# Another order of the same instructions on all five engines of an attention and channel-mix layer

**Profile.** The page is one execution under the profiler, slowest core; times in us unless marked ns, Lnnn a source line. Parts: engine busy times, 40 slices in busy tenths (PEclk is TensorE's granted clock), DMA queues, the critical chain, the costliest instruction groups (busy, mean ns, idle before and its releaser), DMA issues.

```text
span 1840.1 us, 38678 instructions
## 1 busy us (share of the span) xinstructions
PE 1743.8 (95%) x12804; PEld 1116.5 (61%) x12804; DVE 1456.4 (79%) x5196; ACT 1306.3 (71%) x2536; POOL 1163.6 (63%) x1070
## 2 busy tenths in 40 slices
PE   3799999999999999999999999999999999999995
PEld 2556666666665666665666666666666666666652
DVE  3678888888887888888888888888888878888760
ACT  2477777777776777777777777777777777777752
POOL 2456776666676666676666677666667766666731
PEclk9899999999999999999999999999999999999985
DMA  7335454433544443445444455544345544435421
GB/s 144 88 75 119 115 128 103 119 95 95 129 113 117 115 95 97 117 113 130 102 109 99 101 121 122 126 105 102 97 110 119 124 111 117 94 96 122 102 50 48
DMA packets 140174, 197.04 MB, mean 107 GB/s; under 512 B 27048, under 2 KB 80424, under 8 KB 139976
## 3 DMA queue, kind: packets, MB, share of 16 engines
q10 hardware_dynamic: 56624, 101.35, 23.6%
q1 hardware_dynamic: 83352, 93.22, 21.1%
HBM read 52.83 MB, written 18.87 MB: 39 GB/s over the span
## 4 chain that ended last, share of the span: by engine, by line
PE 65%; DVE 12%; POOL 7%; DMA 6%; issue 4%; ACT 3%; SPq 2%; POOLq 0%; ACTq 0%; DVEq 0%
PE av_ps L463 15%; PE unit_ps L365 13%; PE unit_ps L359 13%; PE exp_ps L449 11%; PE max_ps L433 10%; DVE max_ps L652 7%; DMA rec<-rscratch 3%; POOL mb_lo L769 2%; DMA rscratch<-sums 2%; POOL parts L764 2%; POOL xa_lo L799 2%; DVE act_sb L704 2%; DVE mx L652 2%; PE unit_ps L393 1%; ACT xa_hi L614 1%
## 5 line engine op out<-in xcount | busy, mean ns | idle before, releaser
L652 DVE CUSTOM_DVE_ANT_0 max_ps<-max_ps,causal 128x128 f32<-128x128 f32 (+3 forms) x2048 | 948.5, 514 | 184.6 <-PE max_ps L433 183.9
L449 PE MATMUL exp_ps<-q_stack,k_stack 64*128 64x256 f32 (+2 forms) x2048 | 533.6, 380 | 10.1 <-ACT p_second L519 5.7
L433 PE MATMUL max_ps<-k_stack,q_stack 62*128 62x256 f32 (+2 forms) x2048 | 483.7, 372 | 12.6 <-DVE mx L652 12.0
L449 PEld LDWEIGHTS exp_ps<-q_stack,k_stack 64*128 64x128 f32 x2048 | 293.8, 187 | 212.0 <-issue 87.0
L519 ACT ACTIVATE p_first<-exp_ps 128x512 f32<-128x512 f32 x512 | 290.2, 600 | 146.0 <-PE exp_ps L449 137.9
L433 PEld LDWEIGHTS max_ps<-k_stack,q_stack 62*128 62x128 f32 x2048 | 267.7, 186 | 131.5 <-DVE mx L652 59.7
L519 ACT ACTIVATE p_second<-exp_ps 128x384 f32<-128x384 f32 x512 | 242.4, 495 | 107.5 <-PE exp_ps L449 101.5
L652 DVE DVE_READ_ACCUMULATOR2_ANT mx<- 128x1 f32 x2048 | 282.1, 138 | 0.0
L747 POOL TENSOR_SCALAR_AFFINE_SELECT p_first<-p_first 128x512 f32<-128x512 f32 x128 | 83.8, 655 | 229.9 <-ACT p_first L519 229.9
L760 POOL TENSOR_TENSOR rot<-rot,tmp 128x512 f32<-128x512 f32 x64 | 82.7, 1293 | 134.2 <-DVE tmp L694 134.2
L519 ACT ACTIVATE p_third<-exp_ps 128x512 f32<-128x512 f32 x256 | 150.0, 591 | 19.0 <-PE exp_ps L449 14.3
(11 more groups left out here) (126 smaller groups left out, 4145.1 us busy)
## 6 DMA issues: line engine op xcount, KB each, us to landing
q_stack<-parts ACTq DMA_DIRECT2D x192, 256.0 KB, 4.3
k_stack<-parts ACTq DMA_DIRECT2D x192, 256.0 KB, 4.7
x_in<-in_x SPq DMA_DIRECT2D x32, 512.0 KB, 5.5
y<-in_x SPq DMA_DIRECT2D x32, 512.0 KB, 3.9
num<-av_sb SPq DMA_DIRECT2D x256, 64.0 KB, 3.4
rec<-rscratch SPq DMA_DIRECT2D x32, 512.0 KB, 4.5
out_x<-y SPq DMA_DIRECT2D x32, 512.0 KB, 3.2
q_stack<-negm_hi SPq DMA_DIRECT2D x128, 8.0 KB
```

Source lines behind the costliest of these rows:

```text
L433: last = nc.tensor.matmul(max_ps[:, t % MAX_BANKS, 2 * P * a:2 * P * a + keys], q_stack[par][rows, slot, P * qt:P * qt + P], k_stack[par][ ...
L449: last = nc.tensor.matmul(exp_view(u)[:, h, :], k_stack[par][rows, slot, P * kt:P * kt + P], q_stack[par][rows, slot, q0:S], start=True, s ...
L652: last = nc.vector.tensor_tensor_reduce(out=max_ps[:, t % MAX_BANKS, col:col + keys], in0=max_ps[:, t % MAX_BANKS, col:col + keys], in1=ca ...
```

**Old kernel.**

- time, median of 3 runs (lowest to highest): 1847.29 us (1842.91 to 1847.69)
- the profiled execution, its time: 1841.9 us
- its span: 1840.1 us
- granted clock of TensorE, mean: 0.976
- TensorE busy: 1743.8 us, 95%
- TensorE weight loads: 1116.5 us, 61%
- VectorE busy: 1456.4 us, 79%
- ScalarE busy: 1306.3 us, 71%
- GpSimd busy: 1163.6 us, 63%
- DMA: 197.04 MB, mean 107 GB/s

**Task.**

```python
def reference(x, Wq, bq, Wk, bk, Wv, bv, Wo, bo, token_positions, W_r, W_k, W_v, mu_r, mu_k):
    # x: (32, 512, 256) float32; 16 heads of 16 channels
    xn = layernorm(x)
    Q, K, V = heads(xn @ Wq.T + bq), heads(xn @ Wk.T + bk), heads(xn @ Wv.T + bv)
    Q, K = rope(Q, pos), rope(K, pos)
    scores = where(causal, einsum('bhqd,bhkd->bhqk', Q, K) / 4, -1e9)
    attn = merge(softmax(scores) @ V) @ Wo.T + bo
    prev = xn shifted by one token (zeros first)
    r = sigmoid((mu_r * xn + (1 - mu_r) * prev) @ W_r)
    k = square(relu((mu_k * xn + (1 - mu_k) * prev) @ W_k))
    return x + attn + r * (k @ W_v)
```

**Change tried.** Only the numbers of the tables change; every function, buffer, semaphore and instruction stays. So the same instructions come in another order on each engine. The largest step is 3494 after and 3650 before, so `LATE` stays 3. The description of the change says that the order was searched with a longer delay assumed for every DMA, at as many changes of the array's shape as before. Rows of the tables for the exponentials and some of the maxima are cut here; they change in the same way.

```diff
@@ -41,52 +41,52 @@
 
 
 AT = {
-    "load_x": 22, "stats0": 125, "stats1": 229, "stats2": 258, "stats3": 272, "aggr": 322, "rstd": 631, "center0": 593,
-    "center1": 620, "center2": 621, "center3": 643, "T0": 554, "T1": 604, "read_T0": 670, "read_T1": 680, "low_T0": 462,
-    "low_T1": 475, "mix_k0": 467, "mix_r0": 469, "mix_k1": 486, "mix_r1": 500, "mix_k_hi": 816, "mix_k_lo": 892,
-    "mix_r_hi": 1317, "mix_r_lo": 1429, "QA": 665, "QA+": 676, "QB": 683, "QB+": 693, "KA": 749, "KA+": 847, "KB": 899,
-    "KB+": 912, "rope_QA": 535, "rope_QB": 594, "rope_KA": 784, "rope_KB": 921, "rope_add_q": 852, "split_q": 793,
-    "split_q_lo": 890, "rope_add_k": 1004, "split_k": 1017, "split_k_lo": 1367, "V0": 747, "V0+": 818, "V1": 863,
-    "V1+": 874, "read_V0": 830, "read_V1": 859, "K0": 959, "K0+": 964, "K1": 966, "K1+": 1113, "read_K0": 894,
-    "read_K1": 1284, "square": 1339, "ksq_hi": 1469, "ksq_lo": 1580, "R0": 1309, "R0+": 1457, "R1": 1312, "R1+": 1488,
-    "read_R0": 1514, "read_R1": 1590, "sigmoid": 1736, "F0": 1526, "F0+": 1564, "F1": 1573, "F1+": 1576,
-    "read_F0": 1417, "read_F1": 1443, "load_y": 1759, "y_bias": 2008, "y_gate": 2012, "gather0": 2619, "gather1": 2784,
-    "recip": 2870, "spread": 2927, "spread_read": 3053, "normalize": 3123, "attn_hi": 3162, "attn_lo": 3392, "O0": 3293,
-    "O0+": 3297, "O1": 3302, "O1+": 3305, "read_O0": 3253, "read_O1": 3300, "store": 3650,
+    "load_x": 63, "stats0": 36, "stats1": 42, "stats2": 82, "stats3": 134, "aggr": 212, "rstd": 588, "center0": 474,
+    "center1": 491, "center2": 506, "center3": 576, "T0": 581, "T1": 622, "read_T0": 593, "read_T1": 611, "low_T0": 463,
+    "low_T1": 470, "mix_k0": 465, "mix_r0": 467, "mix_k1": 515, "mix_r1": 537, "mix_k_hi": 853, "mix_k_lo": 1249,
+    "mix_r_hi": 1173, "mix_r_lo": 1587, "QA": 661, "QA+": 695, "QB": 720, "QB+": 722, "KA": 814, "KA+": 929, "KB": 994,
+    "KB+": 995, "rope_QA": 559, "rope_QB": 572, "rope_KA": 734, "rope_KB": 795, "rope_add_q": 1053, "split_q": 825,
+    "split_q_lo": 1178, "rope_add_k": 1289, "split_k": 1008, "split_k_lo": 1532, "V0": 764, "V0+": 906, "V1": 960,
+    "V1+": 973, "read_V0": 864, "read_V1": 911, "K0": 1051, "K0+": 1088, "K1": 1052, "K1+": 1094, "read_K0": 1022,
+    "read_K1": 1163, "square": 1247, "ksq_hi": 1412, "ksq_lo": 1618, "R0": 1324, "R0+": 1443, "R1": 1459, "R1+": 1528,
+    "read_R0": 1556, "read_R1": 1560, "sigmoid": 1737, "F0": 1538, "F0+": 1551, "F1": 1574, "F1+": 1575,
+    "read_F0": 1401, "read_F1": 1468, "load_y": 1606, "y_bias": 2249, "y_gate": 2259, "gather0": 2189, "gather1": 3010,
+    "recip": 2786, "spread": 3065, "spread_read": 3120, "normalize": 2914, "attn_hi": 3087, "attn_lo": 3407, "O0": 3288,
+    "O0+": 3290, "O1": 3302, "O1+": 3367, "read_O0": 3279, "read_O1": 3316, "store": 3494,
 }
 
 MAX_AT = [
-    [1489, 1492, 1496, 1558, 1563, 1566, 1567, 1571, 1588, 1677, 1691, 1692],
...
+    [1461, 1467, 1509, 1552, 1555, 1571, 1607, 1631, 1642, 1670, 1676, 1680],
...
 ]
 TURN_AT = [
-    [1376, 1379, 1384, 1387, 1392, 1418, 1423, 1428, 1449, 1519, 1528, 1535],
...
+    [1347, 1360, 1380, 1405, 1445, 1454, 1476, 1479, 1480, 1566, 1567, 1570],
...
 ]
-M_AT = [[1741], [1957], [2214], [2546]]
-HIGH_AT = [[1770], [1891], [2332], [2644]]
-LOW_AT = [[1631], [1949], [2171], [2440]]
-SEND_AT = [[1619, 1695], [1927, 1961], [2083, 2211], [2410, 2609]]
-LOAD_AT = [[805, 827, 846, 853, 862, 891], [1060, 1314, 1318, 1350, 1414, 1440]]
+M_AT = [[1773], [2026], [2212], [2574]]
+HIGH_AT = [[1790], [1978], [2194], [2615]]
+LOW_AT = [[1611], [1817], [2183], [2419]]
+SEND_AT = [[1460, 1492], [2081, 2082], [2117, 2180], [2252, 2474]]
+LOAD_AT = [[826, 854, 862, 868, 915, 955], [1034, 1041, 1174, 1255, 1431, 1486]]
-MASK_AT = [[2018, 2139, 2280, 2335], [2364, 2399, 2463, 2480], [2739, 2868, 2880, 2891], [2899, 2913, 2920, 2937]]
-AV_AT = [[2061, 2078, 2145, 2170], [2190, 2322, 2443, 2454], [2687, 2699, 2704, 2705], [2761, 2842, 2848, 2849]]
-COPY_AT = [[2153], [2518], [2762], [2845]]
+MASK_AT = [[2257, 2302, 2303, 2325], [2362, 2577, 2614, 2623], [2847, 2848, 2938, 2960], [2962, 3205, 3214, 3223]]
+AV_AT = [[2042, 2159, 2160, 2165], [2235, 2291, 2351, 2352], [2683, 2687, 2701, 2702], [2785, 2875, 2883, 2891]]
+COPY_AT = [[2109], [2521], [2735], [2900]]
...
```

**Predicted.** The prediction took TensorE to bound the kernel where the change acts; from 1847 us it took 7 us, a quarter of the 28 us a perfect order could win, with start and end unchanged, giving 1840 us, between 1812 and 1867.

**Effect.** About level: a run takes 0.36% less time than it did.

The changed kernel took 1839.21 us (median of 6 runs, 1836.65 to 1841.51), the kernel before 1846.73 us (6 runs, 1842.91 to 1847.69): a ratio of 0.9964, with a 95% interval of 0.9951 to 0.9976. On another occasion it took 1838.23 us (12 runs), beside 1847.41 us (17 runs), a ratio of 0.9952 (0.9932 to 0.9971).

The account below looks back on a forecast made before the run.

Parts of the forecast that it names:

- longer leads for the DMAs: In the full pipeline, DMAs issued further ahead of their users should remove part of the visible and hidden waits: 7 us.
- The chances: For the whole kernel: 0.40 for faster, 0.28 for the same and 0.32 for slower.
- TensorE was to bound the kernel: Where the change acts, in the middle 1000 us, TensorE is busy for 983.68 us, VectorE for 832.91.
- A quarter of the 28 us: Over some 1700 us of full pipeline a perfect order wins at most 28 us; 7 us of it was taken.
- the maxima's rows and the loads of the stacks: The DMAs named as getting longer leads, which should take away part of the waits; no size for each.
- The sum: Whole kernel: 1847 us less 7 us of waits taken away gives 1840 us.
- The number of changes of the array's shape: On TensorE, the number of shape changes is said to stay, so their cost was put at no change.
- The start and the end: The fill and the closing chain of DMAs and single operations, 3.99 us of TensorE work in 15 us, keep their length.
- Busy time was to hide waits: On TensorE, a wait of up to 0.16 us after a matmul isn't seen: projections start 0.24 us apart, each counts 0.40.
- The way to a slower kernel: Leads taken from score banks, half-array pairs fall apart: 0.1 us on 8 pairs of 32 sequences, 26 us, near 1866 us.

**Why the prediction was right, and which step of it missed.**

Forecast were 1840 us and a gain of 7 us, from longer leads for the DMAs that take away waits in the middle of the kernel; measured were 1839.21 us and 7.5 us (1846.73 us before, ratio 0.9964, 0.9951 to 0.9976).

The main cause is one wait. After each sequence VectorE's reciprocals go to DRAM and are read back, spread out, by a DMA, and VectorE's multiplication with them, the normalize, needs that read. VectorE takes its work in order, and behind the normalize stands the emptying of the three banks of scores for the maxima, which TensorE fills. A round is here the time between the first transposes of two sequences that follow each other on TensorE; the traces have 27 with a full pipeline. Before, the read landed 9.9 us after the reciprocal started (median, up to 11.4 us) and VectorE was there at 9.8 us; in 13 of 27 rounds it waited, for 11.0 us in all and 2.0 us at most, did not empty the banks of maxima, and TensorE stood, for 9.8 us in all. In three of these rounds TensorE's granted clock then fell to half, and these three hold 7.7 of the 12.1 us by which the 27 rounds were over 53.9 us each. After, the read landed at 9.0 us and VectorE came at 10.4 us, and no such wait was left. Shown by: all orders of before kept, with the read fetching the sequence before's values so that it can go out 0.8 us sooner, the kernel took 1831.01 us, a ratio of 0.9920 (0.9899 to 0.9940); all orders of the changed kernel kept, with the read held up by 1.8 us, it took 1865.61 us, a ratio of 1.0123 (1.0087 to 1.0160).

Point by point:

- The gain is 0.4% of the time, as forecast, so both say that the time hardly moves. The chances put 0.40 on faster and only 0.28 on the same.
- TensorE was to bound the kernel. Held. Its undisturbed round took 53.9 us before and 54.0 us after, so that no order gained anything in a round without such a wait, and the long rounds (up to 57.1 us) are where the gain is.
- A quarter of the 28 us that a perfect order could win was to come from longer leads of the DMAs. The size came out by luck: no row gave the share of a quarter, and the 7.5 us are what is left of a larger gain (13.7 us with the late read alone removed from the kernel before) after losses that the sum did not have. The prediction named the maxima's rows and the loads of the stacks as the DMAs; this step failed. TensorE waited for neither of them in any row of its waits before. The DMA that mattered ends at VectorE and reaches TensorE as "max_ps waits for DVE", the 12.0 us of idle time that stood in the row of the maxima's scores, 9.8 us of them in the full pipeline. The row named the last link, and the prediction did not ask what VectorE had waited for; its waits held the 11.0 us by name.
- The sum took a stall to cost its own length. A stop of 2.31 us was followed by 3.5 us at a granted clock of 0.52 (the 1.2 GHz level) and cost the round 3.2 us. In the traced rounds this happened three times before and never after.
- The number of changes of the array's shape was taken as kept, at no cost. Held: a round has 58 changes in the trace before and 57 after, counted from one matmul's start to the next and with the score matmuls of 62 and 64 rows as one shape.
- The start and the end were to keep their length. Missed in both parts, and they nearly cancel: the fifth sequence began at 234.6 and 232.8 us in two traces and not at 228.6 us, and the end from the last transposes on took 141.3 and 140.0 us and not 144.1 us. Over the traces in which the clock stayed up after the first 93 us the start took 232.5 to 234.6 us with the new order (three traces) and 228.6 and 229.2 us with the old one, so some 4 us seem to belong to the order. With the late read alone removed from the kernel before the end took 141.8 us, so the shorter end may come from the read too; that is one trace and not shown.
- Busy time was to hide waits. Held, and by more than the 0.16 us named. In the changed kernel with its normalize two turns earlier each round was 1.2 us longer, 55.2 us, some 32 us in 27 rounds, while the waits of TensorE that the trace shows went up from 26.1 to 29.5 us only.
- The way to a slower kernel was that the score banks and the pairs of half-array matmuls pay for the leads, 26 us. Not so here: 0.1 us for a round, an estimated 3 us in all. Another search could pay more, for there is little room: the normalize of before two turns later cost 14 us (1861.82 us beside 1847.41 us), as ScalarE's copy then waited 0.6 us in each round, and that of the changed kernel two turns earlier 39 us (1877.17 us beside 1838.23 us).

What stays open: in the changed kernel the read was 0.9 us sooner and its use 0.6 us later, and how much each gave was not told apart. TensorE's new order was not tried alone either. In the rounds looked at, five loads of `q_stack` were issued from 5 us ahead of the reciprocal to 3 us behind it before, and three after, which may let the write ahead of the read land sooner; that was read from the traces and not isolated. The new order also pays something: with the late read alone removed the old order takes 0.9920 of before's time and the new one 0.9952 to 0.9964. The slower start is likely part of it (some 4 us), and the 0.1 us of each round (an estimated 3 us).

**What to carry to other kernels.**

Where the bottleneck engine waits for another one now and then, follow the wait through that engine: one late DMA of a chain can stand behind it, and rounds cut at a fixed instruction show it better than busy shares, as the many equal rounds give the price of the order and the few long ones that of the delays. Give each DMA's user more than the median of the chain, as far as the slowest landings (11.4 us here for a median of 9.9 us). The Trainium skill, in "DMA: Bandwidth & Descriptors", § Rules for kernel authors, advises to issue a DMA early and to wait for it late. The runs agree, with 1831.01 us for the earlier read beside 1844.74 us, and add the limit: the user must not be so late that its own users wait, or stand where its own duration (1.22 us) holds up the bottleneck.

**What the runs showed of the hardware.**

- TensorE's granted clock went to half for 3.4 us behind a gap in its matmuls of 1.3 to 2.3 us in the kernel before (three times); the stop of 2.31 us cost 3.2 us. With the normalize three turns earlier, and most rounds with gaps of 0.7 to 1.5 us, it fell 15 times in 27 rounds. The length of the gap alone does not tell: in the kernel before it stayed up behind gaps of 1.0 us (twice) and 1.3 us, and in the changed kernel with the read held up behind one of 1.77 us.
- The same read-back of 512 KB, issued at the same place in the order of each round, took 4.2 to 5.9 us from issue to landing in the kernel before.
- A DMA of 1 KB put between two others of the sync engine, with a wait for its landing, delayed the second by 1.8 us.
